# Square roots of the last six sequences on ScalarE and VectorE, fewer adds on GpSimd, one root behind the last store

## Chip, cores and metric

The kernel runs on one core of one Trainium2 chip, as one program. The metric is the device time of an execution in microseconds (us). Five engines run their own instruction streams and meet only through semaphores: TensorE (PE), VectorE (DVE), ScalarE (ACT), GpSimd (POOL) and SyncE (SP, which here only issues transfers). Transfers (DMA) run on 16 DMA engines.

## What is computed

Sixteen sequences of 512 tokens with 128 channels go through a state-space layer, a residual and a layer norm, then through a mixture of eight experts (two per token), a residual and a second layer norm. The change is about the second norm:

```python
def _layernorm(x, axis=-1, eps=1e-05):
    m = jnp.mean(x, axis=axis, keepdims=True)
    v = jnp.var(x, axis=axis, keepdims=True)
    return (x - m) / jnp.sqrt(v + eps)
...
x = _layernorm(x + _L0_attn_ref(x, ...), axis=-1)
x = _layernorm(x + _L0_ffn_ref(x, ...), axis=-1)
return x
```

## The kernel before

**Stages.** First the state-space layer of the 16 sequences (to about 405 us of the profiled span), with the first norm, the gates and the scattering of each token's row to the two experts that it chose, `sorted_rows` in device memory. Then 135 tiles of 128 rows go through the experts. TensorE turns a tile and multiplies it (`up`, `down`), ScalarE applies the gelu, VectorE adds bias, weight and residual (`weigh`), and GpSimd's `store(j)` sends the 128 finished rows to their places in `moe_rows` by an indirect transfer. Each token so has two rows there, and each of them carries half of what the second norm needs: their sum is twice the input of the norm, which is why the epsilon is `4 * EPS`.

**Second norm.** Sequence n is 4 blocks of 128 tokens on 128 partitions. Its steps are: load both row sets (SP, `load_moe`, two transfers of 256 KB), add them (VectorE `add_rows`, blocks 1 to 3; GpSimd `add_experts`, block 0), `out_statistics` and `out_moments` (VectorE, four instructions each), `out_variance` (VectorE: variance plus epsilon into `fve`, mean negated), `root` (GpSimd: `fve` to the power -0.5 into `frs`, then mean times `frs` into `fnb`), `finish` in two halves (ScalarE: scale by `frs`, shift by `fnb`, two blocks each), and a transfer to `out`.

**Early and late sequences.** Sequences 0 to 9 (`n < EARLY`) are complete before the last tiles, so their norms run between the tiles: `add_experts(n)` in front of `store(95 + 4n)`, `root(n - 1)` in front of the store behind it, and `send(n)` from ScalarE's queue. Sequences 8 and 9 are finished on ScalarE after its last gelu. Sequences 10 to 15 are the tail: SP waits until all stores have landed, issues their twelve loads in a row, and the three engines then work through six sequences, with nothing else to do. In the last sequence VectorE writes blocks 2 and 3 of the result and ScalarE blocks 0 and 1.

**What sets the order.** Every engine's stream is written out by hand and executed in order: what stands behind a wait waits too. In the tail VectorE has, for each n, statistics, moments, variance, and then `add_rows(n + 1)`; GpSimd has `add_experts(n + 1)` and then `root(n)`; ScalarE `finish(n)`; SP the send of n. Semaphores: `fin_step` counts three VectorE steps per sequence (add, statistics, moments), `moe_sum` GpSimd's add, `fve_ready`, `frs_ready` and `fnb_ready` the three values, `fout_ready` ScalarE's blocks.

Of the kernel before, what the change touches and what calls it, by code (L numbers as in the profile page):

```python
# [54 lines left out]
LOG_TERMS = (13, 11, 9, 7, 5, 3)  # L55
SP_STEPS = 13
SP_AHEAD = 9
LN_STEPS = 2
# [7 lines left out]
FIN_STEPS = 3  # L66
ON_POOL = 1
FIN = 4
FIN_TILES = 4
# [22 lines left out]
def build(nc, t, out):  # L92
    ctx = ExitStack()
    with ctx:
# [35 lines left out]
        ones_b = sb("ones_b", [P, P], BF16)  # L130
        neg_half = sb("neg_half", [P, NC])
        iota8 = sb("iota8", [P, E])
        tile_no = sb("tile_no", [P, 1])
# [115 lines left out]
        fnb = [sb(f"fnb{n}", [P, NC]) for n in range(SEQS)]  # L249

        def expert_rows(n):

            return yy[n % FIN] if n < EARLY else yy_late[n - EARLY]

# [17 lines left out]
        def y_bank(j):  # L272
# [21 lines left out]
         state_psum, ss_psum, out_psum, rank_psum, S_psum) = [sem(n) for n in names_pe]  # L294
        names_act = ("xT_ready", "abs_done", "ev_ready", "L_ready", "tap0_done", "Btok_ready", "sq_done", "cur_ready", "S_ready",
                     "rowB_ready", "eg_ready", "decays_ready", "xc_ready", "sz_ready",
                     "xD_ready")
        (xT_ready, abs_done, ev_ready, L_ready, tap0_done, Btok_ready, sq_done, cur_ready, S_ready, rowB_ready,
         eg_ready, decays_ready, xc_ready, sz_ready, xD_ready) = [sem(n) for n in names_act]
        names_dve = ("x1_ready", "Gm_ready", "M_ready", "Xdt_ready", "v_ready", "yv_ready", "state_ready",  # L300
                     "sp_step", "a_ready", "tap_done", "conv_done", "carried_ready", "ln_step", "ve_ready", "shift_ready",
                     "u_ready", "gate_step", "chosen_ready", "ms_ready", "pos_step", "rank_read",
                     "rows_ready", "parts_ready", "split_step")
        (x1_ready, Gm_ready, M_ready, Xdt_ready, v_ready, yv_ready, state_ready, sp_step, a_ready,
         tap_done, conv_done, carried_ready, ln_step, ve_ready, shift_ready, u_ready, gate_step, chosen_ready,
         ms_ready, pos_step, rank_read, rows_ready, parts_ready, split_step) = [sem(n) for n in names_dve]
        names_pool = ("slot_ready", "place_step", "picks_made", "Xdd_ready", "decayed_ready", "g_ready", "rms_ready", "rstd_ready", "scaled_ready")
# [15 lines left out]
        fin_out = [sem(f"fin_out{i}") for i in range(FIN)]  # L323
        last_half = sem("last_half")
        (moe_sum, fin_step, fve_ready, frs_ready, fnb_ready, fout_ready) = [
            sem(n) for n in ("moe_sum", "fin_step", "fve_ready", "frs_ready", "fnb_ready", "fout_ready")]
# [506 lines left out]
        def _(act):  # L833
# [16 lines left out]
            def enter_dt(g, lo, hi):  # L850

                e = ev[:, lo * NH:hi * NH]
                act.wait_ge(v_ready, hi // GROUP)
                act.activation(e, v[:, lo * NH:hi * NH], ACT.Abs).then_inc(abs_done, 1)
                act.wait_ge(abs_done, g + 1)
                act.activation(e, e, ACT.Exp, scale=-1.0).then_inc(ev_ready, 1)
# [194 lines left out]
            def gelu(j):  # L1051
# [47 lines left out]
        def _(dve):  # L1099
# [13 lines left out]
            link = chain(const_step, 1)  # L1113
            dve.memset(w_dt[:, DT:Q], 0.0)
            dve.memset(parts[:, :, :], 0.0).then_inc(const_ready, 1)
            dve.memset(ones[:, :], 1.0).then_inc(const_ready, 1)
# [42 lines left out]
            def softplus_step(g, lo, hi, k):  # L1159
# [5 lines left out]
                if k == 0:  # L1165
                    dve.wait_ge(ev_ready, g + 1)
                else:
                    dve.wait_ge(sp_step, SP_STEPS * g + k)
                if k == 0:
# [21 lines left out]
                else:  # L1191
# [3 lines left out]
                        neg_a[:, :].unsqueeze(1).unsqueeze(1).broadcast_to([P, seqs, NC, H]), ALU.mult)  # L1195
                ins.then_inc(sp_step if k < SP_STEPS else a_ready, 1)

            def split(g, lo, hi):

                sums = p4[:, 0:(hi - lo) * NH].rearrange("p (n e) -> p n e", e=NH)  # L1200
                high, mid, low = (parts[:, lo:hi, Q * k:Q * k + NH] for k in range(3))
                link = chain(split_step, 3 * g)
                dve.wait_ge(sums_psum, g + 1)
# [292 lines left out]
            def add_rows(n):  # L1496

                dve.wait_ge(seq_in[n], 48)
                if n < EARLY:
                    wait(dve, fout_ready, NC * (n - FIN + 1))  # L1500
                y = expert_rows(n)
                dve.tensor_tensor(summed(n)[:, ON_POOL:NC], y[:, 0, ON_POOL:NC], y[:, 1, ON_POOL:NC],
                                  ALU.add).then_inc(fin_step, 1)

            def out_statistics(n):

                dve.wait_ge(fin_step, FIN_STEPS * n + 1)
                for c in (*range(ON_POOL, NC), *range(ON_POOL)):
                    if c == 0:
# [72 lines left out]
            dve.wait_ge(frs_ready, n + 1)  # L1582
            dve.wait_ge(fnb_ready, n + 1)
            for c in range(NC // 2, NC):
# [5 lines left out]
        def _(pool):  # L1590
# [196 lines left out]
            for j in range(TILES):  # L1787
# [19 lines left out]

# [37 lines left out]
```

## Time and profile before

| | |
|---|---|
| median of three runs | 738.95 us (738.9 to 740.38) |
| the profiled execution | 742.68 us, its span 740.5 us |
| busy in the span: PE / DVE / ACT / POOL | 648.5 / 544.4 / 477.5 / 466.8 us |
| last `store` issued by GpSimd | 710.39 us |
| loads of the tail issued by SP | 712.85 to 719.19 us |
| last engine instruction ends | 732.78 us |

The span counts from the first to the last instruction; all times of the rows below are us from its start. The time of an execution holds some 2 us beside the span. Between the last engine instruction and the end of the span lie the last stores to `out` and the end of the program. In a row of the timeline the second number is the time from the group's start to its end; what stands in brackets is how long the engine stood idle before it, and who released it. Busy shares over the whole span say nothing about the tail, where TensorE does nothing.

### The profile page before, as it was taken

The numbers are of one execution on the slowest core, as the hardware profiler recorded it, in microseconds if no ns is written. First come the engines' busy times: TensorE is split into PE (matmuls) and PEld (weight loads), VectorE is DVE, ScalarE is ACT, GpSimd is POOL, SyncE is SP. The second block draws the span as 40 slices with busy tenths as digits, with TensorE's granted clock in tenths as the row PEclk, the third lists the DMA queues.
The fourth block names the chain that finished last, engine by engine and source line by source line (L and its number), as shares of the span: only waits on it lengthen the run. The fifth ranks groups of instructions, "written<-read, shape, count | busy, mean of one in ns | idle before, by whom it ended". The sixth has DMA issues, their size and how long they took to land.

```text
span 740.5 us, 19511 instructions
## 1 busy us (share of the span) xinstructions
PE 648.5 (88%) x4811; PEld 514.5 (69%) x4811; DVE 544.4 (74%) x1850; ACT 477.5 (64%) x1212; POOL 466.8 (63%) x696
## 2 busy tenths in 40 slices
PE   7799999999999999999977798878799999999810
PEld 5466666656666666667556798878799999898810
DVE  4798888998888988889884465554466666787744
ACT  5857877778787778787772554444455555577624
POOL 5023577877778877888766645645444455666654
PEclk9999999999999999999999989999999999999965
DMA  9440011011110111110103122222322223455353
GB/s 251 161 160 15 20 41 44 24 37 34 41 44 27 36 38 34 44 45 22 38 16 81 48 64 66 63 70 69 68 77 68 70 66 94 138 171 154 118 175 117
DMA packets 56668, 54.50 MB, mean 74 GB/s; under 512 B 9562, under 2 KB 45918, under 8 KB 56304
## 3 DMA queue, kind: packets, MB, share of 16 engines
q1 hardware_dynamic: 45840, 33.67, 16.3%
q0 software_dynamic: 8416, 16.93, 6.7%
q10 hardware_dynamic: 2304, 2.65, 1.0%
q8 instruction: 44, 0.72, 0.4%
q14 instruction: 64, 0.52, 0.3%
HBM read 31.05 MB, written 22.63 MB: 72 GB/s over the span
## 4 chain that ended last, share of the span: by engine, by line
PE 38%; POOL 21%; issue 20%; ACT 7%; DVE 5%; DMA 2%; SPq 2%; another core or an unknown queue 2%; POOLq 1%; DVEq 1%; ACTq 1%
PE p L690 13%; POOL sorted_rows L1690 8%; PE pl L681 5%; PE p L681 3%; POOL gt L1653 3%; PE pj L511 2%; ACT xT L1056 2%; POOL moe_rows L1766 2%; POOL Xdd L1703 2%; POOL rstd L1708 1%; PE p L724 1%; POOLq L89 1%; PE p L764 1%; PE p L753 1%
## 5 line engine op out<-in xcount | busy, mean ns | idle before, releaser
L1766 POOL DMA_INDIRECT moe_rows<-xT x135 | 135.4, 1003 | 123.4 <-DVE xT L1383 84.6
L690 PE MATMUL p<-w,xT 128*128 x1080 | 148.0, 280 | 20.2 <-ACT xT L1056 16.8
L1056 ACT ACTIVATE xT<-pl,b_sb 128x128 f32<-128x128 f32 x360 | 103.2, 371 | 87.6 <-PE p L690 47.9
L690 PEld LDWEIGHTS p<-w,xT 128*128 128x128 f32 x1080 | 132.4, 193 | 27.4 <-issue 27.1
L1139 DVE SCALAR_TENSOR_TENSOR acc<-pj,conv_w_sb,acc 128x511 f32<-128x511 f32 (+2 forms) x192 | 141.2, 735 | 9.9 <-ACT acc L909 8.0
L1690 POOL DMA_INDIRECT sorted_rows<-pair,slot x128 | 128.3, 1002 | 30.5 <-issue 30.5
L1379 DVE TENSOR_TENSOR xT<-p,b_sb 128x128 f32<-128x128 f32 x135 | 39.2, 290 | 107.4 <-PE p L690 72.1
L681 PE MATMUL pl<-xT 128*128 128x128 f32 x720 | 99.1, 278 | 11.0 <-issue 8.1
L681 PEld LDWEIGHTS pl<-xT 128*128 128x128 f32 x720 | 89.1, 193 | 14.6 <-issue 13.7
L1056 ACT ACTIVATE xT<-p,b_sb 128x128 f32<-128x128 f32 x180 | 51.6, 371 | 30.7 <-PE p L690 19.4
L511 PE MATMUL pj<-xT,w_xbc 128*128 128x512 f32 x128 | 66.5, 602 | 0.0
L909 ACT ACTIVATE acc<-pj,conv_b_sb,conv_w_sb 128x512 f32<-128x512 f32 x64 | 49.8, 778 | 22.0 <-issue 13.0
L1371 DVE COPY xT<-w 128x512 f32 x135 | 62.8, 465 | 0.0
L747 PEld LDWEIGHTS p<-M,Xdt 128*64 128x64 f32 x512 | 27.1, 137 | 44.7 <-issue 42.4
L1703 POOL TENSOR_TENSOR Xdd<-Xdt,cur 128x256 f32<-128x256 f32 x48 | 29.6, 616 | 42.3 <-DVE Xdt L1423 27.9
L1653 POOL TENSOR_TENSOR gt<-yv,sz 128x256 f32<-128x256 f32 x64 | 47.1, 736 | 9.5 <-DVE yv L1443 8.8
L1216 DVE TENSOR_TENSOR M<-pl,Gm 128x512 f32<-128x512 f32 x64 | 43.9, 686 | 11.7 <-issue 8.4
L1383 DVE SCALAR_TENSOR_TENSOR xT<-xT 128x128 f32<-128x128 f32 x135 | 48.6, 360 | 4.9
L681 PE MATMUL p<-xT 128*128 128x128 f32 x360 | 49.3, 279 | 1.0 <-issue 1.0
L844 ACT ACTIVATE pl<-pl 128x512 f32<-128x512 f32 x64 | 37.3, 582 | 19.6 <-PE pl L537 19.4
L681 PEld LDWEIGHTS p<-xT 128*128 128x128 f32 x360 | 45.0, 195 | 1.5 <-issue 1.3
L747 PE MATMUL p<-M,Xdt 128*64 128x128 f32 x512 | 42.5, 287 | 3.2 <-issue 1.7
(248 smaller groups left out, 1340.8 us busy)
## 6 DMA issues: line engine op xcount, KB each, us to landing
xT<-sorted_rows SPq DMA_DIRECT2D x135, 65.0 KB
xres<-in_x SPq DMA_DIRECT2D x16, 256.0 KB, 3.0
w<-in_w SPq DMA_DIRECT2D x2, 2048.0 KB, 10.2
acc<-moe_rows SPq DMA_DIRECT2D x12, 256.0 KB
xT<-moe_rows SPq DMA_DIRECT2D x12, 256.0 KB, 5.4
out<-sz ACTq DMA_DIRECT2D x10, 256.0 KB
moe_rows<-xT POOLq DMA_INDIRECT x135
sorted_rows<-pair,slot POOLq DMA_INDIRECT x128
```

What stands on the lines that cost most here:

```text
L511: pe.matmul(pj[k % 2][:, :], w_xbc[:, k * P:(k + 1) * P], xT[:, q.n, :], start=True, stop=True).then_inc(proj_psum, 1)
L681: mm = pe.matmul(h_bank[j % 3][:, f * P:(f + 1) * P], w1e[j % 4][:, f * P:(f + 1) * P], sT[j % 4], start=True, stop=True)
L690: mm = pe.matmul(y_bank(j)[:, 0:P], hT[j % 4][:, f, :], w2[:, bass.ds(e, 1), f, :].rearrange("p e d -> p (e d)"), start=(f == 0), stop=(f ...
L747: mm = pe.matmul(p7[half, (h // 2) * P:(h // 2 + 1) * P], Xdt[c % 2][:, h * HD:(h + 1) * HD], M[c % 2][:, h, :], start=(h < 2), stop=(c == ...
L909: act.activation(acc[:, c, :], pj[c % 2][:, :], ACT.Identity, bias=conv_b[:, c:c + 1], scale=conv_w[:, c, TAPS - 1:TAPS]).then_inc(tap0_do ...
L1056: act.activation(hT[j % 4][:, f, :], h_bank[j % 3][:, f * P:(f + 1) * P], ACT.Gelu, bias=b1[:, bass.ds(e * FB + f, 1)]).then_inc(hT_ready, 1)
L1139: ins = dve.scalar_tensor_tensor(out=acc[:, k, j:TOKS], in0=pj[k % 2][:, 0:TOKS - j], scalar=conv_w[:, k, TAPS - 1 - j:TAPS - j], in1=acc[ ...
L1371: dve.tensor_copy(w1e[j % 4], w1[:, bass.ds(expert[j], 1), :].rearrange("p e f -> p (e f)")).then_inc(w1e_ready, 1)
L1383: dve.scalar_tensor_tensor(out=ye[j % 8], in0=ye[j % 8], scalar=xs[k][:, P + 1:P + 2], in1=xs[k][:, 0:P], op0=ALU.mult, op1=ALU.add).then_ ...
L1653: pool.tensor_tensor(gt[:, :, c * P:(c + 1) * P], yv[c % 2][:, :, :], sz[s.par][:, :, c * P:(c + 1) * P], ALU.mult).then_inc(g_ready, 1)
L1690: pool.indirect_dma_start(out=sorted_rows[:, :], out_offset=bass.IndirectOffsetOnAxis(slot[q.par][:, c, k:k + 1], 0), in_=(rowA, rowB)[k][ ...
L1766: pool.indirect_dma_start(out=moe_rows[:, :], out_offset=bass.IndirectOffsetOnAxis(xs[k][:, P:P + 1].bitcast(I32), 0), in_=ye[j % 8], in_o ...
```

## The change

It has four parts, and some of the names change.

1. For sequences 10 to 15 `out_variance` and `root` are gone. `late_root` on ScalarE takes the square root of the variance, with `4 * EPS` added as its bias (a new column `four_eps`), into `frs`. `late_terms` on VectorE turns that into its reciprocal and then makes `fnb` from mean, -1 and `frs`. `late_std` and `late_scale` count them.
2. Orders: VectorE now has `add_rows(n + 1)` in front of `late_terms(n)`; ScalarE has `late_root(n + 1)` between the two halves of `finish(n)`.
3. GpSimd adds block 0 only up to sequence 12 (`POOL_SUMS = 13`); for 13, 14 and 15 `add_rows` adds all four blocks.
4. `root(8)` moves from in front of `store(132)` to behind the last store, `store(134)`.

Semaphores are saved elsewhere by counting on one what two counted (`dt_step` for `sp_step` and `split_step`; `ev_ready` for `abs_done` too); the instructions there are the same. `four_eps` costs one memset on VectorE at the start of the program.

```diff
+POOL_SUMS = 13
...
+        def on_pool(n):
+            return ON_POOL if n < POOL_SUMS else 0
...
+            def late_root(n):
+                act.wait_ge(fin_step, FIN_STEPS * (n + 1))
+                act.activation(frs[n][:, :], fmv[n][:, :, 1], ACT.Sqrt, bias=four_eps[:, 0:1]).then_inc(late_std, 1)
+
             def finish(n, half):
-                if half == 0:
+                if half == 0 and n < EARLY:
                     act.wait_ge(frs_ready, n + 1)
                     act.wait_ge(fnb_ready, n + 1)
-                    if n < EARLY:
-                        wait(act, fin_out[n % FIN], 16 * (n // FIN))
+                    wait(act, fin_out[n % FIN], 16 * (n // FIN))
+                elif half == 0:
+                    act.wait_ge(late_scale, 2 * (n - EARLY + 1))
...
             for n in range(sent, SEQS):
+                if n == EARLY:
+                    late_root(n)
                 finish(n, 0)
+                if EARLY <= n < SEQS - 1:
+                    late_root(n + 1)
                 if n < SEQS - 1:
                     finish(n, 1)
...
+            def late_terms(n):
+                done = 2 * (n - EARLY)
+                dve.wait_ge(late_std, n - EARLY + 1)
+                dve.reciprocal(frs[n][:, :], frs[n][:, :]).then_inc(late_scale, 1)
+                dve.wait_ge(late_scale, done + 1)
+                dve.scalar_tensor_tensor(out=fnb[n][:, :], in0=fmv[n][:, :, 0], scalar=-1.0, in1=frs[n][:, :],
+                                         op0=ALU.mult, op1=ALU.mult).then_inc(late_scale, 1)
...
             for n in range(EARLY, SEQS):
                 out_statistics(n)
                 out_moments(n)
-                out_variance(n)
                 if n + 1 < SEQS:
                     add_rows(n + 1)
+                late_terms(n)
...
-                if 0 < n <= EARLY and step == 1:
+                if 0 < n < EARLY - 1 and step == 1:
                     root(n - 1)
                 store(j)
 
+            root(EARLY - 2)
             root(EARLY - 1)
-            add_experts(EARLY)
-            for n in range(EARLY + 1, SEQS):
+            for n in range(EARLY, POOL_SUMS):
                 add_experts(n)
-                root(n - 1)
-            root(SEQS - 1)
```

ScalarE at the end of its stream. `sz` holds the results of sequences 8 and 9, `xT` those of the late ones, and the number behind `frs` and `fnb` is the sequence. Before:

```order
L1066 ACTIVATE sz0<-xc1,fnb9,frs9 128x128 [waits fin_out1,fnb_ready,frs_ready]
L1066 ACTIVATE sz0<-xc1,fnb9,frs9 128x128 x3
L1072 DMA out_0<-sz0 128x512 [waits fout_ready]
L1066 ACTIVATE xT<-xT,fnb10,frs10 128x128 [waits fnb_ready,frs_ready]
L1066 ACTIVATE xT<-xT,fnb10,frs10 128x128 x3
L1066 ACTIVATE xT<-xT,fnb11,frs11 128x128 [waits fnb_ready,frs_ready]
L1066 ACTIVATE xT<-xT,fnb11,frs11 128x128 x3
```

Now:

```order
L1080 ACTIVATE sz0<-xc1,fnb9,frs9 128x128 x3
L1086 DMA out_0<-sz0 128x512 [waits fout_ready]
L1070 ACT_TABLE_LOAD
L1070 ACTIVATE frs10<-fmv10,four_eps 128x4 [waits fin_step]
L1080 ACTIVATE xT<-xT,fnb10,frs10 128x128 [waits late_scale]
L1080 ACTIVATE xT<-xT,fnb10,frs10 128x128
L1070 ACTIVATE frs11<-fmv11,four_eps 128x4 [waits fin_step]
L1080 ACTIVATE xT<-xT,fnb10,frs10 128x128 x2
L1080 ACTIVATE xT<-xT,fnb11,frs11 128x128 [waits late_scale]
```

One table load comes in, once, ahead of the first root, and each later root stands between the halves of the sequence before it.

VectorE for one late sequence, 12, and the add of the next one. Before:

```order
L1511 BN_STATS fst12<-xT 128x6 [waits fin_step]
L1511 BN_STATS fst12<-xT 128x6 x2
L1511 BN_STATS fst12<-xT 128x6 [waits moe_sum]
L1518 BN_AGGR fmv12<-fst12 128x2 [waits fin_step,const_ready]
L1518 BN_AGGR fmv12<-fst12 128x2 x3
L1524 TENSOR_SCALAR fve12<-fmv12 128x4 [waits fin_step]
L1525 TENSOR_SCALAR fmv12<-fmv12 128x4
L1502 TENSOR_TENSOR xT<-xT 128x384 [waits seq_in13]
```

Now:

```order
L1530 BN_STATS fst12<-xT 128x6 [waits fin_step]
L1530 BN_STATS fst12<-xT 128x6 x2
L1530 BN_STATS fst12<-xT 128x6 [waits moe_sum]
L1537 BN_AGGR fmv12<-fst12 128x2 [waits fin_step,const_ready]
L1537 BN_AGGR fmv12<-fst12 128x2 x3
L1521 TENSOR_TENSOR xT<-xT 128x512 [waits seq_in13]
L1549 RECIPROCAL frs12<-frs12 128x4 [waits late_std]
L1551 SCALAR_TENSOR_TENSOR fnb12<-fmv12,frs12 128x4 [waits late_scale]
```

Two small instructions ahead of the add have become two behind it, and the second of these needs the first.

GpSimd from `store(131)` on. Before, to the root of sequence 10:

```order
L1766 DMA moe_rows<-xT 16384x128 [waits ye_ready,const_ready]
L1781 TENSOR_TENSOR frs8<-fve8,neg_half 128x4 [waits fve_ready]
L1783 TENSOR_TENSOR fnb8<-fmv8,frs8 128x4 [waits frs_ready]
L1766 DMA moe_rows<-xT 16384x128 [waits ye_ready,const_ready] x3
L1781 TENSOR_TENSOR frs9<-fve9,neg_half 128x4 [waits fve_ready]
L1783 TENSOR_TENSOR fnb9<-fmv9,frs9 128x4 [waits frs_ready]
L1776 TENSOR_TENSOR xT<-xT 128x128 [waits seq_in10]
L1776 TENSOR_TENSOR xT<-xT 128x128 [waits seq_in11]
L1781 TENSOR_TENSOR frs10<-fve10,neg_half 128x4 [waits fve_ready]
```

Now, to the end of its stream:

```order
L1792 DMA moe_rows<-xT 16384x128 [waits ye_ready,const_ready] x4
L1807 TENSOR_TENSOR frs8<-fve8,neg_half 128x4 [waits fve_ready]
L1809 TENSOR_TENSOR fnb8<-fmv8,frs8 128x4 [waits frs_ready]
L1807 TENSOR_TENSOR frs9<-fve9,neg_half 128x4 [waits fve_ready]
L1809 TENSOR_TENSOR fnb9<-fmv9,frs9 128x4 [waits frs_ready]
L1802 TENSOR_TENSOR xT<-xT 128x128 [waits seq_in10]
L1802 TENSOR_TENSOR xT<-xT 128x128 [waits seq_in11]
L1802 TENSOR_TENSOR xT<-xT 128x128 [waits seq_in12]
```

The root of sequence 8 went behind the four stores, and the roots of 10 to 15 and the adds of 13 to 15 are gone.

## Rows read from the trace of the kernel before

**Rows 1.** Chain of waits in the tail: start, length, what the chain runs through
```profile
714.17 5.27 DMA xT<-moe_rows
...
730.52 1.01 POOL frs L1781
```

**Rows 2.** Timeline, VectorE, sequence 12 and the start of 13
```profile
722.44 0.87 DVE L1511 BATCH_NORM_STATS2 fst<-xT 128x6 f32<-128x128 f32 x4
723.42 0.38 DVE L1518 BATCH_NORM_AGGREGATE fmv<-fst 128x2 f32<-128x6 f32 x4
...
723.91 0.16 DVE L1525 TENSOR_SCALAR fmv<-fmv 128x4 f32<-128x4 f32 x1
723.98 0.55 DVE L1502 TENSOR_TENSOR xT<-xT 128x384 f32<-128x384 f32 x1
724.57 0.87 DVE L1511 BATCH_NORM_STATS2 fst<-xT 128x6 f32<-128x128 f32 x4
```

**Rows 3.** Timeline, all engines, last sequence
```profile
728.82 0.87 DVE L1511 BATCH_NORM_STATS2 fst<-xT 128x6 f32<-128x128 f32 x4
729.79 0.38 DVE L1518 BATCH_NORM_AGGREGATE fmv<-fst 128x2 f32<-128x6 f32 x4
...
730.52 1.01 POOL L1781 TENSOR_TENSOR frs<-fve,neg_half 128x4 f32<-128x4 f32 x1 [0.59 <-DVE fmv L1525]
731.61 0.20 POOL L1783 TENSOR_TENSOR fnb<-fmv,frs 128x4 f32<-128x4 f32 x1
731.90 0.88 ACT L1066 ACTIVATE xT<-xT,fnb,frs 128x128 f32<-128x128 f32 x2 [0.22 <-POOL fnb L1783]
731.92 0.60 DVE L1585 TENSOR_SCALAR xT<-xT,frs,fnb 128x128 f32<-128x128 f32 x2 [1.47 <-POOL fnb L1783]
```

**Rows 4.** Timeline, sequences 11 and 12, VectorE and GpSimd
```profile
720.05 0.87 DVE L1511 BATCH_NORM_STATS2 fst<-xT 128x6 f32<-128x128 f32 x4
...
721.53 0.46 POOL L1776 TENSOR_TENSOR xT<-xT 128x128 f32<-128x128 f32 x1
721.59 0.82 DVE L1502 TENSOR_TENSOR xT<-xT 128x384 f32<-128x384 f32 x1
```

**Rows 5.** Lines L840, L994, L1230 (ns, min/median/max), and the page's costliest groups
```profile
L840 ACT ACT_TABLE_LOAD  x1: 1283/1283/1283, 3.6 to 3.6; - x1
L840 ACT ACTIVATE neg_a<-neg_a x1: 206/206/206, 4.9 to 4.9; 128x4 f32<-128x4 f32 x1
...
L994 ACT ACTIVATE eg<-scaled x16: 226/228/231, 70.0 to 414.9; 128x32 f32<-128x32 f32 x16
...
L1230 DVE RECIPROCAL gsum<-gsum x16: 166/167/168, 84.8 to 446.3; 128x4 f32<-128x4 f32 x16
...
L1056 ACT ACTIVATE xT<-pl,b_sb 128x128 f32<-128x128 f32 x360 | 103.2, 371 | 87.6 <-PE p L690 47.9
```

**Rows 6.** Transfers: timeline; one load's size, us to landing; window's busy, clock, DMA
```profile
708.74 0.34 ACTq L1072 DMA_DIRECT2D out<-sz  x1
714.47 0.34 ACTq L1072 DMA_DIRECT2D out<-sz  x1
715.12 0.43 SPq L456 DMA_DIRECT2D xT<-moe_rows  x1
...
xT<-moe_rows SPq DMA_DIRECT2D x1, 256.0 KB, 5.7
...
720.00:722.00 2.00, 0.00 (x0) 0.00 (x0) 1.83 (x12) 0.32 (x1) 1.92 (x5) 0.50 1.05 406
```

**Rows 7.** Timeline around the last three stores: VectorE, GpSimd, and ScalarE's sequence 9
```profile
706.57 0.35 DVE L1383 SCALAR_TENSOR_TENSOR xT<-xT 128x128 f32<-128x128 f32 x1
706.66 0.31 POOL L1783 TENSOR_TENSOR fnb<-fmv,frs 128x4 f32<-128x4 f32 x1
707.76 1.03 POOL L1766 DMA_INDIRECT moe_rows<-xT  x1 [0.79 <-DVE xT L1383]
...
712.79 1.65 ACT L1066 ACTIVATE sz<-xc,fnb,frs 128x128 f32<-128x128 f32 x4 [4.08 <-POOL fnb L1783]
```

More of the change, by code:

```diff
@@ L56 @@
 SP_STEPS = 13
+DT_STEPS = SP_STEPS + 3
 SP_AHEAD = 9
@@ L131, in build @@
         neg_half = sb("neg_half", [P, NC])
+        four_eps = sb("four_eps", [P, 1])
         iota8 = sb("iota8", [P, E])
@@ L294, in build @@
          state_psum, ss_psum, out_psum, rank_psum, S_psum) = [sem(n) for n in names_pe]
-        names_act = ("xT_ready", "abs_done", "ev_ready", "L_ready", "tap0_done", "Btok_ready", "sq_done", "cur_ready", "S_ready",
+        names_act = ("xT_ready", "ev_ready", "L_ready", "tap0_done", "Btok_ready", "sq_done", "cur_ready", "S_ready",
                      "rowB_ready", "eg_ready", "decays_ready", "xc_ready", "sz_ready",
                      "xD_ready")
-        (xT_ready, abs_done, ev_ready, L_ready, tap0_done, Btok_ready, sq_done, cur_ready, S_ready, rowB_ready,
+        (xT_ready, ev_ready, L_ready, tap0_done, Btok_ready, sq_done, cur_ready, S_ready, rowB_ready,
          eg_ready, decays_ready, xc_ready, sz_ready, xD_ready) = [sem(n) for n in names_act]
         names_dve = ("x1_ready", "Gm_ready", "M_ready", "Xdt_ready", "v_ready", "yv_ready", "state_ready",
-                     "sp_step", "a_ready", "tap_done", "conv_done", "carried_ready", "ln_step", "ve_ready", "shift_ready",
+                     "dt_step", "a_ready", "tap_done", "conv_done", "carried_ready", "ln_step", "ve_ready", "shift_ready",
                      "u_ready", "gate_step", "chosen_ready", "ms_ready", "pos_step", "rank_read",
-                     "rows_ready", "parts_ready", "split_step")
-        (x1_ready, Gm_ready, M_ready, Xdt_ready, v_ready, yv_ready, state_ready, sp_step, a_ready,
+                     "rows_ready", "parts_ready")
+        (x1_ready, Gm_ready, M_ready, Xdt_ready, v_ready, yv_ready, state_ready, dt_step, a_ready,
          tap_done, conv_done, carried_ready, ln_step, ve_ready, shift_ready, u_ready, gate_step, chosen_ready,
-         ms_ready, pos_step, rank_read, rows_ready, parts_ready, split_step) = [sem(n) for n in names_dve]
+         ms_ready, pos_step, rank_read, rows_ready, parts_ready) = [sem(n) for n in names_dve]
         names_pool = ("slot_ready", "place_step", "picks_made", "Xdd_ready", "decayed_ready", "g_ready", "rms_ready", "rstd_ready", "scaled_ready")
@@ L324, in build @@
         last_half = sem("last_half")
+        late_std = sem("late_std")
+        late_scale = sem("late_scale")
         (moe_sum, fin_step, fve_ready, frs_ready, fnb_ready, fout_ready) = [
@@ L853, in enter_dt @@
                 act.wait_ge(v_ready, hi // GROUP)
-                act.activation(e, v[:, lo * NH:hi * NH], ACT.Abs).then_inc(abs_done, 1)
-                act.wait_ge(abs_done, g + 1)
+                act.activation(e, v[:, lo * NH:hi * NH], ACT.Abs).then_inc(ev_ready, 1)
+                act.wait_ge(ev_ready, 2 * g + 1)
                 act.activation(e, e, ACT.Exp, scale=-1.0).then_inc(ev_ready, 1)
@@ L1114, in _ @@
             dve.memset(w_dt[:, DT:Q], 0.0)
+            dve.memset(four_eps[:, :], 4 * EPS)
             dve.memset(parts[:, :, :], 0.0).then_inc(const_ready, 1)
@@ L1165, in softplus_step @@
                 if k == 0:
-                    dve.wait_ge(ev_ready, g + 1)
+                    dve.wait_ge(ev_ready, 2 * g + 2)
                 else:
-                    dve.wait_ge(sp_step, SP_STEPS * g + k)
+                    dve.wait_ge(dt_step, DT_STEPS * g + k)
                 if k == 0:
@@ L1195, in softplus_step @@
                         neg_a[:, :].unsqueeze(1).unsqueeze(1).broadcast_to([P, seqs, NC, H]), ALU.mult)
-                ins.then_inc(sp_step if k < SP_STEPS else a_ready, 1)
+                ins.then_inc(dt_step if k < SP_STEPS else a_ready, 1)
             def split(g, lo, hi):
@@ L1201, in split @@
                 high, mid, low = (parts[:, lo:hi, Q * k:Q * k + NH] for k in range(3))
-                link = chain(split_step, 3 * g)
+                link = chain(dt_step, DT_STEPS * g + SP_STEPS)
                 dve.wait_ge(sums_psum, g + 1)
@@ L1501, in add_rows @@
                 y = expert_rows(n)
-                dve.tensor_tensor(summed(n)[:, ON_POOL:NC], y[:, 0, ON_POOL:NC], y[:, 1, ON_POOL:NC],
+                dve.tensor_tensor(summed(n)[:, on_pool(n):NC], y[:, 0, on_pool(n):NC], y[:, 1, on_pool(n):NC],
                                   ALU.add).then_inc(fin_step, 1)
@@ L1507, in out_statistics @@
                 dve.wait_ge(fin_step, FIN_STEPS * n + 1)
-                for c in (*range(ON_POOL, NC), *range(ON_POOL)):
-                    if c == 0:
+                for c in (*range(on_pool(n), NC), *range(on_pool(n))):
+                    if c < on_pool(n):
                         dve.wait_ge(moe_sum, n + 1)
@@ L1577, in _ @@
                 out_moments(n)
-                out_variance(n)
                 if n + 1 < SEQS:
                     add_rows(n + 1)
+                late_terms(n)
             n = SEQS - 1
-            dve.wait_ge(frs_ready, n + 1)
-            dve.wait_ge(fnb_ready, n + 1)
+            dve.wait_ge(late_scale, 2 * (n - EARLY + 1))
             for c in range(NC // 2, NC):
```

## Prediction

> **What bounds the kernel now.** The change touches the end of the program and, through one root, the last three stores. I read the tail in this order: the chain of waits, to see which transfer and which engine come last; the timeline of one sequence, for the period at which the six late sequences pass; the last sequence alone, for what follows when nothing more can overlap.
>
> The chain runs through the transfer that brings sequence 11, 5.27 us to 719.44 [rows 1]. From there to 730.5 it is VectorE: between the statistics of 12 and of 13 lie 724.57 - 722.44 = 2.13 us [rows 2], and VectorE hardly rests in them. The turn before that is longer, 722.44 - 720.05 = 2.39 [rows 2, 4], since VectorE's add took 0.82 there, beside an add of GpSimd's that had begun 0.06 earlier, where 0.55 is usual [rows 2, 4]. Then the chain changes to GpSimd: the power of the last sequence, 1.01 us [rows 1, 3]. I call the start of the last statistics, 728.82, the mark. Moments end at the mark + 1.35 (729.79 + 0.38 - 728.82), GpSimd's two instructions at + 2.99, and then ScalarE and VectorE write the halves: VectorE is done at + 3.70, ScalarE at + 3.96, 732.78 [rows 3]. What follows, 7.7 us to the end of the span at 740.5, is the last store and the program's end; I leave it as it is.
>
> So two things can be won: the turn of VectorE, and the 1.6 us between the last moments and the last halves.
>
> **The change, part by part.** Times are those of the profiled execution (span 740.5, execution 742.68); what the sum gives is taken off the median of the runs, 738.95.
>
> Root 8 behind the stores. Its second instruction ends at 706.97, and the row for store 132 is ready at 706.92 [rows 7]. GpSimd then needs 0.79 before the store's own instruction starts, and names VectorE as what it waited for [rows 7]. Only the 0.05 between these two can go: the stores, and with them the loads of the tail, come **0.05** earlier. What is queued behind root 8 on the other side is ScalarE: sequence 8 was finished at 708.7 and its store issued at 708.74 [rows 6]. Now sequence 8 takes the place that 9 had, from 712.79 for 1.65 [rows 7], its store is issued at about 714.45, and sequence 9 follows with 1.65 more, to 716.1, its store to about 716.5.
>
> The table load, 1.28 us [rows 5], stands behind that and has nothing to wait for: 716.5 + 1.3 = 717.8. VectorE asks for the first root only behind the add of sequence 11, about 719.9, so ScalarE's idle time hides it with over 1.5 us to spare. If that cover were gone, it would cost up to 1.28 once.
>
> The stores among the loads. In the window 720 to 722 the DMA engines are busy for 1.05 of the time at 406 GB/s [rows 6], so bytes that come in there push others back: 256 KB at 406 GB/s are 0.65 us. Before, the store of 9 was among the loads already (issued 714.47), that of 8 was not [rows 6]. Now 8 is where 9 was, so sequence 11 should land as before, and 9 comes in behind it, among the loads of sequence 12. The second of these was issued at 715.12 and landed 5.7 us later, at 720.8 [rows 6]; with 0.65 more that is 721.5. VectorE comes to this add at about 721.45 (below), so I count **+0.03**. The bounds: nothing, and 0.65 if sequence 11 itself is pushed back. The row leaves open how the engines share between two queues. The Trainium skill, "DMA: Bandwidth & Descriptors", section "Queues, rings and completion order", says that each DMA engine goes round the queues with work, packet by packet. By that the store of 8 takes turns with sequence 11, as that of 9 did, and the sum stays; if the two stores overlapped, it would be the late rival below.
>
> VectorE's turn. Removed are the two small instructions between moments and add. Instructions that don't need each other overlap by 0.09 (723.91 + 0.16 against 723.98 [rows 2]); I use 0.08. Added are a reciprocal, 0.17 (four columns [rows 5]), a gap of 0.04 as between the last moments and other dependent steps (the last statistics' add ends at 724.53, statistics start at 724.57 [rows 2]), and the product, which has no row of its own: 0.17, like the 0.16 of the four-column instruction [rows 2]. A turn is then 1.36 (statistics and moments) + 0.55 (add) + 0.17 + 0.04 + 0.17 - 3 x 0.08 = **2.05**. For the adds of 13, 14 and 15 VectorE takes 512 columns for 384. Bounds 0 and 0.18 (a third of 0.55); taking the four-column 0.17 as the fixed part, a column costs 0.38 / 380 = 1.0 ns, so **0.13**: 2.18.
>
> Does the root arrive in time? It is ScalarE's activation of four columns with a bias from memory. No row has both. Four columns without that bias took 0.206; 128 columns with it, 0.371 [rows 5]. From 4 to 32 columns it grows by 0.022, 0.79 ns a column [rows 5], and 0.371 - 124 x 0.79 ns = 0.27; I take 0.27, bounds 0.206 and 0.371. A hand-over between engines takes 0.09 (731.81 to 731.90 [rows 3]). The root is there at 1.36 + 0.09 + 0.27 + 0.09 = 1.81 after the statistics began; VectorE asks for it behind the add, at 1.75 (384 columns) or 1.88 (512). It waits 0.06 once, and not in the wide turns. ScalarE itself needs 0.27 + 4 blocks, about 2.0, per turn, and is not the bound.
>
> The marks. Sequence 11: the add at 719.46 - 0.05, then reciprocal and product of 10, statistics at 720.18 (before 720.05). Sequence 12: + 2.05 + 0.06 + 0.03 = 722.32 (before 722.44: this turn no longer meets GpSimd's add, or meets it as the earlier ones did, where VectorE kept its 0.55). Then three turns of 2.18: the mark is 728.86, **0.04 later** than before. VectorE's turn wins nothing: what it loses in small instructions comes back in wider adds.
>
> The last sequence. Moments at + 1.36, root to + 1.72, hand-over, reciprocal, gap, product: + 2.19; VectorE's half + 0.04 + 0.60 = + 2.83, 0.87 earlier than + 3.70. ScalarE has, by its new order, the second half of 14 (0.88) between the root and this sequence: to about + 2.5, then 0.88 more: + 3.34, against + 3.96. ScalarE is the later one, so **-0.62**.
>
> Sum: 0.04 - 0.62 = -0.58 (the 0.05 and 0.03 are in the mark). 738.95 - 0.6 = **738.4**; the span 739.9. The memset at the start lies in VectorE's wait for its first loads; 0.06 if it didn't.
>
> **Rivals.**
> *The loads come late (chance 0.17).* If the stores of 8 and 9 both run against sequence 11, it lands 0.65 later, everything behind it too, and the gain is gone: 738.4 + 0.65 = 739.0. For it: the window is full. Against: the store of 9 is issued 1.7 us after that of 8 on the same queue.
> *ScalarE's root sets the turn (0.12); ends on the other side.* VectorE now waits for another engine in each turn, where before nothing waited inside VectorE's loop. If the root with what surrounds it takes T in place of 0.27, the turn of 11 and the last sequence lose T - 0.27 each, and three turns T - 0.34 each. From T = 0.43 the loss is 0.6 and the change is slower; at 0.44, a 128-column activation [rows 3], 739.0; at 0.73 it is slower by 0.2%; at 0.88, twice that, 741.2. For it: no square root is in the trace. Against: four columns took 0.206.
> *More than forecast (0.11).* If the wide adds cost nothing (0.39 less in three turns) and the root takes 0.206 (0.06 + 0.06 less): 737.9. For over 0.2% the runs would have to fall well besides.
> *It does nothing (0.05):* if the end is set not by the halves but by the stores to `out` that are under way, 738.9. Against: before, the last store was issued only after ScalarE's last block.
>
> **How the numbers follow.** The forecast, 738.0 to 738.8, has 0.55. 0.2%, 1.5 us, is about what a measurement of this kernel can tell from no change, and the runs before spread by 1.48. The range takes in the late loads and a slow root up to 0.44 with both (739.6), and at the other end 737.9 less 0.3 for the spread of a median: 737.6 to 739.6. Faster by over 0.2% (below 737.47) needs the case of more than forecast and a low median: 0.1. Slower (above 740.43) needs T over 0.73, or both bad rivals with a high median: 0.06. Within: 0.84.
>
> **What would show it.** In the profile after: no power on GpSimd behind 715 us; the last moments 1.36 behind the mark and ScalarE's last block about 2.0 behind them, not 2.6; turns of 2.05 to 2.2; the first root long before VectorE asks for it; sequence 11's add still at 719.4. I am wrong if VectorE stands idle before its reciprocal in each turn (the root's rival), if the add of 11 starts past 720 (the loads'), or if the last block comes early and the span does not follow.

## The result and the profile after

The changed kernel took 731.94 us, the median of 5 runs (731.0 to 734.41), against 738.9 for 5 runs of before beside it (737.71 to 740.38): a ratio of 0.992, with a 95% interval of 0.9894 to 0.9946. Here and below the ratio is estimated from all runs of both kernels and is not the quotient of the two medians (0.9906 here). By the ratio the change gains 5.9 us (4.0 to 7.8), by the medians 7.0, where 0.6 were forecast. The forecast range, 737.6 to 739.6, does not hold it.

The tail shows first that the steps that were forecast came out nearly as forecast. This is the timeline of the kernel after for its last sequence, all engines: start, length, engine, line, operation, tiles, and in brackets the idle time before and what ended it.

```profile
723.10 0.87 DVE L1530 BATCH_NORM_STATS2 fst<-xT 128x6 f32<-128x128 f32 x4
723.45 3.43 SPq L468 DMA_DIRECT2D out<-xT  x4
724.07 0.38 DVE L1537 BATCH_NORM_AGGREGATE fmv<-fst 128x2 f32<-128x6 f32 x4
724.48 0.30 ACT L1070 ACTIVATE frs<-fmv,four_eps 128x4 f32<-128x4 f32 x1 [0.29 <-DVE fmv L1537]
724.68 1.63 ACT L1080 ACTIVATE xT<-xT,fnb,frs 128x128 f32<-128x128 f32 x4
724.81 0.18 DVE L1549 RECIPROCAL frs<-frs 128x4 f32<-128x4 f32 x1 [0.36 <-ACT frs L1070]
725.02 0.16 DVE L1551 SCALAR_TENSOR_TENSOR fnb<-fmv,frs 128x4 f32<-128x4 f32 x1
725.22 0.60 DVE L1611 TENSOR_SCALAR xT<-xT,frs,fnb 128x128 f32<-128x128 f32 x2
```

The mark, the start of the last statistics, is 723.10. The moments end at the mark + 1.35 as before; the square root takes 0.30; VectorE's half ends at + 2.72 (725.82) and ScalarE's last block at + 3.21 (724.68 + 1.63 = 726.31), against + 3.70 and + 3.96 in [rows 3]. The halves are through 0.75 earlier behind the mark, where 0.62 was the forecast.

That is not 6 or 7 us. To see what else became shorter I measure both tails from one event, the issue of the first load of the late sequences on SyncE, since what lies ahead of it differs from execution to execution. The end of the span is the end of the program (740.55 and 728.87 with two decimals). These are two rows of the timeline of after around that issue; before's first load was issued at 712.85.

```profile
707.19 6.29 SPq L465 DMA_DIRECT2D xT<-moe_rows  x12
...
711.28 1.28 ACT L1070 ACT_TABLE_LOAD   x1 [0.40 <-ACT sz L1080]
```

| | before | after | difference |
|---|---|---|---|
| first load to the end of the last block | 19.93 (712.85 to 732.78) | 19.12 (707.19 to 726.31) | -0.81 |
| last block to the end of the span | 7.77 (to 740.55) | 2.56 (to 728.87) | -5.21 |
| sum | 27.70 | 21.68 | -6.02 |

So the larger part went in the stretch that the prediction set down as "the last store and the program's end; I leave it as it is". Nothing in it is busy time, so the timeline shows nothing there. The waits of SyncE's queue do show it: engine and line, what it waited for, us in total, times, longest. These are those of before, 700 to 741.

```profile
SPq L94 <- PEq L94: 5.5, 1, 5.5
SPq L501 <- DMA out<-xT: 1.4, 2, 1.0
```

And these of after, 700 to 729.

```profile
SPq L510 <- DMA out<-xT: 1.5, 2, 0.8
SPq L96 <- PEq L96: 0.2, 1, 0.2
```

The last stores (L501, L510) are waited for equally long in both. Behind them SyncE comes to the program's end, the line of the `with` that closes the program (L94, in after L96), and there it waits 5.5 us before the change and 0.2 after. The view names PEq as the last to report; what took the time is in the listing of that line, with the instructions of the sequencers: operation, count, ns min/median/max, first and last start. Before:

```profile
L94 PEldq DRAIN  x1: 735/735/735, 707.2 to 707.2; - x1
L94 POOLq DRAIN  x1: 8745/8745/8745, 731.6 to 731.6; - x1
L94 ACTq DRAIN  x1: 859/859/859, 732.0 to 732.0; - x1
L94 DVEq DRAIN  x1: 580/580/580, 732.0 to 732.0; - x1
...
L94 SPq DRAIN  x1: 7/7/7, 735.1 to 735.1; - x1
L94 SPq EVENT_SEMAPHORE  x1: 17/17/17, 740.5 to 740.5; - x1
```

After:

```profile
L96 POOLq DRAIN  x1: 9003/9003/9003, 715.3 to 715.3; - x1
L96 ACTq DRAIN  x1: 1126/1126/1126, 725.2 to 725.2; - x1
L96 DVEq DRAIN  x1: 641/641/641, 725.2 to 725.2; - x1
...
L96 SPq DRAIN  x1: 7/7/7, 728.6 to 728.6; - x1
L96 SPq EVENT_SEMAPHORE  x1: 17/17/17, 728.8 to 728.8; - x1
```

Each engine ends its stream with a DRAIN, and by the experiments below the program ends when all of them are through. The row of a DRAIN starts before the engine's last instruction is over, so its length holds the rest of that work: ScalarE's in after ends at 726.3 (725.2 + 1.126), as its last block does (726.31), and VectorE's at 725.8, as its half does (725.82). GpSimd's goes on. Before, its last instruction is the product of the last sequence, over at 731.81 [rows 3], and the drain ends at 740.32 (731.57 + 8.745), 8.5 us later and 5.3 past SyncE's own (735.06). After, it is the sum of sequence 12:

```profile
715.32 0.46 POOL L1802 TENSOR_TENSOR xT<-xT 128x128 f32<-128x128 f32 x1 [0.55 <-DMA xT<-moe_rows]
```

This is over at 715.78, the drain ends at 724.3, again 8.5 us later, and the late sequences hide it.

The theory, then: of the gain some 0.8 us is the shorter halves, which were forecast, and some 5.2 the drain, which was not. The rival: the drain only fills a time in which something else ends the program, and the gain is from GpSimd's sums or from the early root's new place.

### The profile page after: what moved, and what is told of

Its sections match the earlier page's. It is cut to its first block, busy times and chain, and to the rows that moved or that the text cites. A ratio compares the mean times of both kernels' runs of the same rounds, so it can differ in the third digit from the quotient of the medians.

```text
span 728.9 us, 19497 instructions
## 1 busy us (share of the span) xinstructions
PE 648.8 (89%) x4811; PEld 516.6 (71%) x4811; DVE 544.2 (75%) x1851; ACT 480.4 (66%) x1219; POOL 456.1 (63%) x681
## 4 chain that ended last, share of the span: by engine, by line
PE 36%; POOL 26%; issue 18%; DVE 6%; ACT 5%; another core or an unknown queue 2%; POOLq 2%; DMA 2%; DVEq 1%; SPq 0%; ACTq 0%
PE p L699 13%; POOL sorted_rows L1716 11%; PE pl L690 8%; POOL gt L1679 4%; PE p L690 4%; POOL Xdd L1729 2%; POOL rstd L1734 2%; POOLq L91 2%; ACT xT L1065 2%; PE pj L520 2%; PE pj L682 1%; POOL moe_rows L1792 1%; POOL decayed L1723 1%; POOL half L1705 1%
```

## Experiments

The kernels behind the first two rows ran in three groups, each on another chip and with runs of before beside it (medians 742.34, 741.62 and 738.38 us). I compare ratios to before, and from each profiled execution the tail from the first load's issue to the end of the span, and its last part, from the end of the last block.

| kernel | median us | ratio to before (95%) | first load to span end | last block to span end |
|---|---|---|---|---|
| before | 738.9 | 1 | 27.70 | 7.77 |
| after | 731.94 | 0.992 (0.9894 to 0.9946) | 21.68 | 2.56 |
| after, once more | 735.89 | 0.9913 (0.9882 to 0.9944) | 21.48 | 2.57 |
| after, GpSimd's stream ends with the last product | 741.51 | 0.9989 (0.9973 to 1.0005) | 26.46 | 7.74 |
| the same, one sequence earlier | 740.63 | 0.9962 (0.9941 to 0.9984) | 23.93 | 5.74 |
| the first, with a drain by hand behind the sums | 736.59 | 0.9915 (0.9887 to 0.9943) | 21.79 | 2.59 |
| before, only the late roots off GpSimd | 737.84 | 0.994 (0.9917 to 0.9963) | 21.15 | 2.59 |
| before, only the sums to sequence 12 | 738.92 | 1.0001 (0.9974 to 1.0028) | 27.94 | 7.77 |
| before, only the early root moved | 742.12 | 0.9998 (0.9978 to 1.0018) | 27.28 | 7.77 |
| after, the early root moved back | 736.49 | 0.9935 (0.9916 to 0.9955) | 21.24 | 2.61 |
| after, sums to 14 and three blocks on VectorE | 734.83 | 0.991 (0.9883 to 0.9938) | 21.19 | 2.92 |

The last column is the one to read for the drain. From the first load to the mark the executions still scatter, 14.98 to 16.20 us, also between kernels with the same code there. Behind the mark they repeat: from it to the end of the last block lie 3.96 to 3.97 with the late roots on GpSimd and 3.21 to 3.22 without (2.98 in the last row).

**GpSimd ends last again.** In the kernel after, at the end of GpSimd's stream:

```diff
             for n in range(EARLY, POOL_SUMS):
                 add_experts(n)
+            pool.wait_ge(late_scale, 2 * (SEQS - EARLY))
+            pool.memset(pad_tile[0:1, 0:1], 0.0)
```

> The kernel after, with one GpSimd instruction more: a memset of one element of an unused scratch tile, at the end of GpSimd's stream, that waits for the last product of the last sequence (about 725.2 of the span). Nothing else is changed, and nobody waits for it. Theory 1 (the drain): GpSimd's DRAIN at the program's end takes about 9 us (8.75 in the trace of before, 9.00 in that of after) and starts only when GpSimd's stream is through; before it began behind the sixteenth root and ended 5.2 us behind SyncE's last event, after it is hidden behind the last three sequences. With the memset it starts at about 725.3, ends at about 734.3, and the program ends some 5.6 us later: 737.5 us. Theory 2 (the drain is only another name for something that ends late anyway; the gain comes from the shorter halves and from GpSimd's adds): the time stays, 731.9 us.

One instruction of 0.09 us, for which nobody waits, took nearly all of the gain back: the ratio is 0.9989, against 0.9915 for the third kernel of the same group (with a drain by hand, below), which does the same work with its drain hidden. That is 0.74% of 742.34, 5.5 us. The listing of the program's end and SyncE's wait there, in this kernel:

```profile
L96 POOLq DRAIN  x1: 8598/8598/8598, 732.6 to 732.6; - x1
...
L96 SPq DRAIN  x1: 7/7/7, 736.1 to 736.1; - x1
```

```profile
SPq L96 <- PEq L96: 5.3, 1, 5.3
```

The drain starts at 732.6 and ends at 741.2, and the 5.3 us of waiting are back. The rival of the drain as a mere name falls. What is left against before is 27.70 - 26.46 = 1.2 us in the tail and 0.8 (-0.4 to 2.0) by the ratio. This is near the prediction's 0.58, but not by its path, since the end is still the drain's: that starts 2.13 behind the mark, with the last product, where before it started 2.75 behind it, and takes 0.15 less. These make 0.77; the other 0.47 lies ahead of the mark.

**The drain's start shifted.** The same, with the memset one sequence earlier:

```diff
-            pool.wait_ge(late_scale, 2 * (SEQS - EARLY))
+            pool.wait_ge(late_scale, 2 * (SEQS - EARLY) - 2)
```

> As the first kernel, but the memset waits for the product of the last sequence but one, some 2.1 us earlier. Theory 1: the drain starts at about 723.2, ends at about 732.2 and the program 3.5 us later than the kernel after: 735.4 us, 2.1 below the first kernel: the end follows the drain's start one for one. Theory 2: 731.9 us.

```profile
L96 POOLq DRAIN  x1: 8598/8598/8598, 729.8 to 729.8; - x1
...
L96 SPq DRAIN  x1: 7/7/7, 735.2 to 735.2; - x1
```

```profile
SPq L96 <- PEq L96: 3.3, 1, 3.3
```

The drain starts 15.1 us behind the first load (729.8 - 714.7) instead of 17.6 (732.6 - 715.0), and the tail is 2.5 shorter: one for one. Behind the last block it is 2.0 (7.74 - 5.74), as is the fall of SyncE's wait; the other 0.5 lies ahead of the mark. The times alone would not have shown it: the medians differ by 0.9, and the intervals of the two ratios overlap. Against the third kernel it is 0.0047 x 742.34 = 3.5 us slower by the ratios, as expected, and 3.15 behind the last block (5.74 - 2.59).

**A drain by hand.** The first kernel, with one more line behind the sums:

```diff
                 add_experts(n)
+            pool.drain()
             pool.wait_ge(late_scale, 2 * (SEQS - EARLY))
             pool.memset(pad_tile[0:1, 0:1], 0.0)
```

> As the first kernel, but GpSimd also has a drain of its own right behind its last sum (sequence 12), before the memset. It asks what the 9 us are. Theory 1a (a flush of what GpSimd had issued before, the indirect transfers and stores among it, paid once): the drain written by hand takes the 9 us at about 715, where they are hidden, the one at the end is short, and the time is that of the kernel after: 731.9 us. Theory 1b (every DRAIN of GpSimd costs that much, or the one at the end alone does, whatever was drained before): the last one still takes about 9 us, and the time is that of the first kernel: 737.5 us.

This is the listing of the line with the drain written by hand:

```profile
L1831 POOLq DRAIN  x1: 9002/9002/9002, 720.5 to 720.5; - x1
```

and this the program's end in the same kernel:

```profile
L96 POOLq DRAIN  x1: 154/154/154, 730.4 to 730.4; - x1
...
L96 SPq DRAIN  x1: 7/7/7, 733.9 to 733.9; - x1
```

The price is paid once, for what GpSimd did before, and not at the end as such: the drain by hand took the 9.0 us beside the late sequences, the last one took 0.15, and although GpSimd's stream ends as late as in the first kernel, the time is that of after (0.9915).

**Only the roots off GpSimd.** In the kernel before, the late roots as in the change, with the semaphores and the column that go with them, but GpSimd's sums and the early root as they were (in part):

```diff
+POOL_SUMS = 16
...
-            add_experts(EARLY)
-            for n in range(EARLY + 1, SEQS):
+            for n in range(EARLY, POOL_SUMS):
                 add_experts(n)
-                root(n - 1)
-            root(SEQS - 1)
...
+                dve.reciprocal(frs[n][:, :], frs[n][:, :]).then_inc(late_scale, 1)
```

> The kernel before, with the late roots on ScalarE and VectorE as in the change, but GpSimd adds up its blocks of all sequences as before, and the root of sequence 8 stands in front of the last store as before. So only the roots leave GpSimd; its stream ends with the sum of sequence 15, at about 721, instead of the root of sequence 15 at 731.6. Theory 1: GpSimd's drain is then over at about 730, a little behind SyncE's last event at most, and the whole gain but some tenths is there: about 733.0 us. Theory 2 (the gain comes from taking GpSimd's adds off the last three sequences or from the early root's new place): the halves alone give 0.6 to 0.8, about 738 us.

```profile
L96 POOLq DRAIN  x1: 9002/9002/9002, 725.2 to 725.2; - x1
...
L96 SPq DRAIN  x1: 7/7/7, 734.2 to 734.2; - x1
```

The ratio, 0.994, is 4.5 us of gain (2.7 to 6.2), and the tail is as short as after's: 21.15. With the sum of sequence 15 as GpSimd's last instruction the drain ends at 734.2, just where SyncE does. So the roots alone bring what the drain is worth. The ratio is 0.0025, 1.9 us, above that of the third kernel, with intervals that overlap, so whether the other two parts add to the gain is not shown by the times. For the sums the trace shows the opposite: with them on GpSimd the last three turns of VectorE take 2.05, 2.00 and 2.00 us, where after has 2.13, 2.12 and 2.12. What `POOL_SUMS = 13` buys is room for the drain, which here has almost none left.

**The sums alone.** In the kernel before, `POOL_SUMS = 13` and nothing else:

```diff
-                add_experts(n)
+                if n < POOL_SUMS:
+                    add_experts(n)
                 root(n - 1)
```

> The kernel before with one part of the change: GpSimd adds up to sequence 12, VectorE adds the whole of sequences 13 to 15. The roots of the last six sequences stay on GpSimd, and with them its drain stays last. Theory 1 (the gain is the drain, and comes with the roots): no gain; VectorE's turn grows by 0.13 us for each of three sequences, up to 0.4 us, less what GpSimd's roots come earlier without the sums between them (0.46 us each, off the path in the turns): 738.5 to 739.3 us on the first chip's scale, a ratio of 0.999 to 1.001. Theory 2 (GpSimd's sums set the end): 1 us or more less, a ratio under 0.998.

The ratio is 1.0001 and the tail 27.94, 0.24 longer than before, with three turns of 2.25 where before has 2.12: VectorE's wider adds, without a gain. The interval alone would leave theory 2 up to 1.9 us; the 7.77 behind the last block, unchanged, settle it.

**The early root, both ways.** Moved alone in the kernel before, and moved back alone in the kernel after:

```diff
-                if 0 < n <= EARLY and step == 1:
+                if 0 < n < EARLY - 1 and step == 1:
                     root(n - 1)
...
+            root(EARLY - 2)
```

> The kernel before with that one move alone: the root of sequence 8 behind the last store. The roots of the last six sequences stay on GpSimd, so that its drain still ends last. Theory 1: no change, a ratio of 1.000. Theory 2 (the move is what remains of the gain): 0.6 to 1.5 us less, a ratio of 0.998 to 0.999.

> The kernel after with the root of sequence 8 back in front of the third-last store on GpSimd, where it stands in the kernel before. Theory 1 (this move is worth nothing: the stores of the last tiles wait for the experts' blocks anyway): the time of the kernel after. Theory 2 (the root, 1.45 us of GpSimd, delays the last three stores and with them the loads of the last six sequences): up to 1.5 us more than the kernel after; in the trace the first load then starts later behind TensorE's last matmul: in the kernels with the root behind the last store it was 4.2 to 5.0 us behind it (4.3 in the trace of after), in that with the late roots and the root of sequence 8 in front of the store 6.6 us, in before 4.9 us.

The move alone measures 0.9998, the move back 0.9935 against 0.9913 for the kernel after beside it, with intervals that overlap. From TensorE's last matmul to the first load lie 4.3 us with the root behind the stores (712.97 - 708.65) and 4.4 with it in front (712.33 - 707.93); over all profiled executions it is 4.2 to 5.0 behind (eight) and 4.4 to 6.6 in front (four: 4.4, 4.9, 4.9 and 6.6). The first ratio leaves the move 0.2% either way. The two kernels with the late roots off GpSimd and root 8 in front read 0.994 and 0.9935, those with it behind and the drain hidden 0.991 to 0.992; whether that is the move or scatter can't be told.

**The kernel after once more**, as the measure for that group:

> The kernel after, unchanged, as the measure for the other kernels of this group. The ratio to before should be that of the first measurement, 0.992 within its interval.

It gave 0.9913, so the first result repeats, beside a slower before (741.62).

**A try at a better version.** GpSimd sums two sequences more, and of the last sequence VectorE ends three blocks and ScalarE one, which is stored first (the lines for ScalarE and the stores are left out):

```diff
-POOL_SUMS = 13
+POOL_SUMS = 15
+TAIL = 1
...
-            for c in range(NC // 2, NC):
+            for c in range(TAIL, NC):
                 dve.tensor_scalar(result(n)[:, c, :], summed(n)[:, c, :], frs[n][:, c:c + 1], fnb[n][:, c:c + 1],
```

> A try at a better version: the kernel after, but GpSimd adds up through sequence 14 instead of 12, and of the last sequence's four blocks VectorE ends three and ScalarE one, the one block being stored first. From the traces: with GpSimd adding through 15 the time from the first load to the last engine instruction was 18.56 us against 19.12 to 19.19, so 0.4 us less here; a block on VectorE ends each 0.26 us and on ScalarE each 0.39 us, so that the last instruction ends about 0.2 us earlier. GpSimd's drain starts some 2.5 us later than in the kernel after and is still hidden. By that 0.6 us less than the kernel after. Against it: the last store carries three blocks instead of two, and may land later by what is gained.

The ratio is that of after, 0.991. The timeline of its end:

```profile
732.33 1.25 ACT L1082 ACTIVATE xT<-xT,fnb,frs 128x128 f32<-128x128 f32 x3
732.45 0.18 DVE L1551 RECIPROCAL frs<-frs 128x4 f32<-128x4 f32 x1 [0.36 <-ACT frs L1071]
732.67 0.16 DVE L1553 SCALAR_TENSOR_TENSOR fnb<-fmv,frs 128x4 f32<-128x4 f32 x1
732.86 0.86 DVE L1613 TENSOR_SCALAR xT<-xT,frs,fnb 128x128 f32<-128x128 f32 x3
```

The last block now ends 1.05 behind the product's start (733.72 - 732.67) instead of 1.29 (726.31 - 725.02), 0.24 earlier, but the three blocks land later: from there to SyncE's drain it is 2.70 us, where after has 2.33. What the expectation named against it came, and this part gives 0.24 and takes 0.37. GpSimd's two further sums give 0.23: two turns take 2.02 and 2.00 instead of 2.13 and 2.12. What remains of the two, 0.1, is below the scatter of the loads.

**What the drain's price hangs on.** The kernel after with four drains among the stores, in a single run:

```diff
                 store(j)
+                if j in (10, 11, 40, 100):
+                    pool.drain()
```

> The kernel after with four drains of GpSimd written into its stream: behind the stores of tiles 10, 11, 40 and 100, so that 1, 29 and 60 stores by indirect transfer lie between one drain and the next, and 33 between the last of them and the program's end. What is read are the durations of the five DRAINs; the time itself grows by what they hold up. Theory 1 (a price per indirect transfer issued since the last drain; about 9 us for all of a program's): the drain behind tile 11 takes 0.2 to 0.3 us, those behind 40 and 100 about 1 to 3 us, the last one 1 to 2 us. Theory 2 (a fixed price as soon as one such transfer lies before the drain): each of the five takes about 9 us. Theory 3 (paid once, at the first drain of a program behind GpSimd's work): the one behind tile 10 takes about 9 us, the others about 0.15 us.

The listing of the line in four stretches, one drain each, and of the program's end:

```profile
L1827 POOLq DRAIN  x1: 3286/3286/3286, 436.9 to 436.9; - x1
...
L1827 POOLq DRAIN  x1: 4728/4728/4728, 441.3 to 441.3; - x1
...
L1827 POOLq DRAIN  x1: 5449/5449/5449, 511.1 to 511.1; - x1
...
L1827 POOLq DRAIN  x1: 6474/6474/6474, 639.9 to 639.9; - x1
```

```profile
L96 POOLq DRAIN  x1: 3336/3336/3336, 727.4 to 727.4; - x1
```

The rows of these drains too start before GpSimd's last issue is over (the first at 436.9, beside one that ended at 437.8). Behind the end of the last issue or sum the five run on for 2.4, 2.9, 3.2, 5.2 and 2.8 us. None of the three theories holds as put. The price is not fixed, nor paid only at the first drain, nor proportional: between the first two drains lie one store and one transfer of the rows to be sorted, before the fourth 60 stores, before the last 34 (the expectation counted 33). The last one, 2.8 instead of 8.5, says that earlier drains take a part of it. Together the five run on for 16.5 us instead of 8.5, and the run took 743.16. What GpSimd does in that time stays open.

## Why the prediction was wrong

**The step that failed** is the one that was not worked out: the 7.7 us behind the last block, taken as "the last store and the program's end". The last store is 2.3 of them (732.78 to 735.06, SyncE's drain); the next 5.3 were GpSimd's drain alone, which had begun with the end of GpSimd's last root, in the middle of the last sequence. The sum counted the roots' way off GpSimd by the halves that wait for them, and not by what else stood behind them in GpSimd's stream. So the path was wrong too: before, the end hung on GpSimd's last root and not on ScalarE's last block, and by these rows a last block that came 0.62 earlier, with that root in its place, would have left the end where it was. The prediction asked what would follow if the end were set by something else, but thought only of the stores to `out`; its sign for that case, a last block that comes early and a span that does not follow, does not cover a span that falls by more than the last block. The profile of before held it in two places: the wait of 5.5 us of SyncE at L94, and in the chain of waits a piece of GpSimd's queue at L94 directly behind the power of [rows 1], where its drain starts:

```profile
730.52 1.01 POOL frs L1781
731.53 0.04 issue
731.57 0.24 POOLq L94
```

A sum made with it, now that it is known, would have been: -0.58 for the halves, and for the end the smaller of the drain's lead and what the change moves it by, 740.32 - 735.06 = 5.26; together -5.8, or 733.1 us, inside the measured interval (731.1 to 734.9 from before's 738.9). I took the 7.7 us for the last store's, although SyncE's wait for the stores stood in the same view with 1.4.

**What was right**, by the prediction's own terms:

- VectorE's turn: 2.05 and 2.18 forecast (the first 2.14 with its waits), 2.00 and 2.12 to 2.13 measured (statistics at 714.72, 716.72, 718.85, 720.97, 723.10). The wider adds cost the 0.13 (0.53 to 0.66).
- The root: 0.27 forecast, 0.30 measured. VectorE waits for it only in the last sequence, 0.36, and the rival that it sets the turn did not come.
- The table load, 1.28 at 711.28, lies in ScalarE's idle time: the first root then still waited 0.45 for VectorE.
- The loads: the add of sequence 11 starts 6.72 behind the first load (713.91 - 707.19), before 6.61; the rival of the late loads, 0.65, did not come. The 0.11 tells nothing: over the profiled executions it is 5.74 to 6.84 with both stores among the loads (eight) and 6.23 to 6.61 with one (four). The rule that the prediction took from the Trainium skill, "DMA: Bandwidth & Descriptors", section "Queues, rings and completion order" (the queues take turns), said the same; no execution here speaks against it, and none shows how the turns are taken.
- The last sequence: - 0.75, forecast - 0.62. The forecast's + 3.34 for ScalarE does not follow from its own terms, 1.72 + 2 x 0.88 = 3.48. The measured + 3.21 is less, since ScalarE's four blocks in a row take 1.63 and start 0.10 before the root's row ends (724.68 against 724.48 + 0.30).
- From the first load to the mark: 15.91 against 15.97. The forecast was + 0.04, or + 0.09 from the first load, which was to come 0.05 earlier. That these are close is in part luck: sequence 11 came 0.33 later behind the first load than before, where 0.18 was forecast, the turns behind it are 0.39 shorter, and this stretch scatters by over 1 us.
- The early root: 0.05 forecast, nothing that can be told measured.

The rival of more than forecast named the right direction for another reason, free wide adds and a faster root; the adds cost their 0.13 and the root took 0.30.

**What stays unexplained.** Halves and drain make 6.0 us in the two profiled executions. The first measurement gives 5.9 by the ratio and 7.0 by the medians, the repeat 6.5 and 5.7, so nothing is left that stands clear of the scatter. The two executions differ by 5.66 us already ahead of the first load, where the code is the same but for the merged semaphores, one memset and the early root's place; since the kernel after with one memset on GpSimd, which has all three, gives the gain back, I put nothing on it. The price of the drain itself has no explanation here.

## What to carry to other kernels

The end of a program is a stage like others: when the last busy row lies microseconds before the end of the span, list the sequencers' instructions at the last line and see which engine's drain is last, before a change is costed by busy rows alone. In this kernel GpSimd's last instruction has to be over 8.5 us ahead of SyncE's own end; one that ends later, however short, moves the end one for one. Whether it is the 263 indirect transfers that GpSimd issues here that make the price is not shown, so in another kernel the length of that drain has to be read first. Where GpSimd has to work late, a drain by hand at an earlier place where it has nothing to do takes the price there, if little follows it: the last drain then took 0.15 us behind one memset, but still 2.8 behind 34 stores and the late sums.

## What the hardware showed that was not expected

GpSimd's first DRAIN behind its work took 8.6 to 9.0 us in every kernel without drains in the loop, and ended 8.49 to 8.51 behind its last instruction in all eleven, whether that was a sum, a product or a memset. It did not matter that its last transfer had been issued 10.6 us (after, 704.68 to 715.3) or 21 us (before, 710.39 to 731.57) earlier. Behind a drain and one memset it took 0.15, and at the program's start, ahead of any transfer, 0.17 us:

```profile
L1838 POOLq DRAIN  x1: 173/173/173, 0.3 to 0.3; - x1
```

ScalarE's square root of four columns with its bias from memory took 0.30 us, 0.09 more than the 0.206 of the four columns in [rows 5]; and its table load was followed by the first root without a gap that anybody waited for.
